# Three score banks instead of two in rows 4 to 6, with projections and turned maxima moved into the maxima's bank pairs

**Profiler page.** How to read it: one execution, slowest core, us unless ns; L and a number is a source line. 1 busy time by engine, 2 the same in 40 slices (tenths; PEclk the granted TensorE clock), 3 DMA queues, 4 the chain that set the end, 5 groups by cost and what they waited for, 6 DMA issues and landing times.

```text
span 559.2 us, 13121 instructions
## 1 busy us (share of the span) xinstructions
PE 483.9 (87%) x4823; PEld 282.9 (51%) x4823; DVE 418.4 (75%) x861; ACT 343.2 (61%) x648; POOL 268.5 (48%) x471
## 2 busy tenths in 40 slices
PE   1999997668877897887798987989999999898897
PEld 1456563222333443443343443447999999644454
DVE  4888748999989989879999776674666666786452
ACT  3456563135767577576468676566666666775873
POOL 3796752335736548446448889740200000066750
PEclk9999999555979999899799898999999999999999
DMA  8899986834424345243225558754645442457651
GB/s 257 288 219 261 308 286 218 301 117 134 124 70 144 96 146 143 83 138 115 77 83 173 173 198 273 272 162 117 142 133 112 98 105 59 132 174 221 198 168 38
DMA packets 97958, 91.62 MB, mean 164 GB/s; under 512 B 30855, under 2 KB 88967, under 8 KB 97887
## 3 DMA queue, kind: packets, MB, share of 16 engines
q1 hardware_dynamic: 88856, 72.56, 43.3%
q0 software_dynamic: 5152, 14.53, 8.6%
q10 hardware_dynamic: 3888, 3.70, 2.3%
HBM read 43.92 MB, written 40.50 MB: 151 GB/s over the span
## 4 chain that ended last, share of the span: by engine, by line
PE 60%; DVE 23%; ACT 7%; DMA 3%; issue 3%; POOL 3%; SPq 0%; DVEq 0%; POOLq 0%; ACTq 0%
PE ps L1485 11%; DVE mx L1066 10%; PE ps L1596 9%; PE ps L1351 9%; PE ps L1586 6%; PE ps L1465 6%; ACT pr_all L963 4%; PE ps L1513 4%; PE ps L1587 3%; DVE mx L1061 3%; PE ps L1388 3%; PE ps L1495 2%; PE ps L1382 2%; PE ps L1460 1%; PE ps L1502 1%
## 5 line engine op out<-in xcount | busy, mean ns | idle before, releaser
L963 ACT ACTIVATE pr_all<-ps 128x512 f32<-128x512 f32 x320 | 177.5, 598 | 90.3 <-PE ps L1465 87.9
L1066 DVE TENSOR_REDUCE mx<-ps 128x2 f32<-128x768 f32 (+1 forms) x192 | 157.3, 864 | 9.5 <-PE ps L1388 7.8
L1465 PE MATMUL ps<-qs,ks 64*128 64x512 f16 (+3 forms) x512 | 108.6, 315 | 18.6 <-ACT pr_all L963 15.6
L775 POOL TENSOR_SCALAR_AFFINE_SELECT pr_all<-pr_all 128x256 f32<-128x256 f32 (+1 forms) x168 | 70.6, 448 | 87.7 <-ACT pr_all L963 87.2
L1485 PE MATMUL ps<-pr_all,vt 128*17 128x512 f32 (+1 forms) x992 | 84.3, 459 | 0.2 <-DVE yqp L1115 0.2
L1388 PE MATMUL ps<-ks,qs 64*128 64x384 f16 (+3 forms) x512 | 80.9, 335 | 0.0
L1382 PE MATMUL ps<-step,pick 64*128 64x128 bf16 (+1 forms) x640 | 59.0, 223 | 22.2 <-DVE mx L1066 17.5
L1465 PEld LDWEIGHTS ps<-qs,ks 64*128 64x128 f16 x512 | 35.7, 97 | 57.3 <-ACT pr_all L963 40.3
L814 POOL DMA_INDIRECT w_low<-sorted_results,pos x16 | 15.3, 958 | 98.7 <-SPq L567 91.5
L1382 PEld LDWEIGHTS ps<-step,pick 64*128 64x128 bf16 x640 | 29.9, 98 | 60.1 <-DVE mx L1066 31.3
L1596 PE MATMUL ps<-vt,pr_all 128*128 x312 | 57.5, 273 | 0.9 <-DVE pr_all L1266 0.7
(11 more groups left out here) (222 smaller groups left out, 912.4 us busy)
## 6 DMA issues: line engine op xcount, KB each, us to landing
qs<-q_parts SPq DMA_DIRECT2D x64, 100.0 KB
ks<-k_parts SPq DMA_DIRECT2D x64, 96.0 KB
sorted_rows<-ecmp POOLq DMA_DIRECT2D x10, 512.0 KB, 6.4
sorted_results<-pr_all SPq DMA_DIRECT2D x39, 128.0 KB, 2.0
k_parts<-pr_all SPq DMA_DIRECT2D x16, 256.0 KB, 2.8
q_parts<-pr_all SPq DMA_DIRECT2D x16, 256.0 KB, 2.8
w_h<-in_L_ffn_W_dram SPq DMA_DIRECT2D x16, 256.0 KB, 3.6
w_l<-in_L_ffn_W_dram SPq DMA_DIRECT2D x16, 256.0 KB, 3.2
```

Source lines behind the costliest of these rows:

```text
L775: pool.affine_select(out=v, in_=v, compare_op=ALU.is_ge, fill=0.0, base=0, pattern=[[0, blocks], [1, P]], channel_multiplier=-1).then_inc( ...
L963: act.activation(dst, src, ACT.Exp, scale=SCORE).then_inc(exp_made, 1)
L1066: last = dve.tensor_reduce(mx[:, n1 % 2, :, 2 * g + c, t], ps[:, 2 * (u % 2):2 * (u % 2) + 2, c0:c0 + w], AX, ALU.max)
L1465: last = pe.matmul(dst[:, c0:c0 + w], ks[rows, p, 2 * g + i, t * P:(t + 1) * P], qs[rows, p, 2 * g + i, t * P:S], start=not masked, stop=T ...
```

**Starting point.**

- time, median of 3 runs: 559.16 us (558.36 to 560.61)
- the profiled execution's own time: 560.92 us
- its span in the profile: 559.2 us
- TensorE matmul busy: 483.9 us, 87%
- VectorE busy: 418.4 us, 75%
- ScalarE busy: 343.2 us, 61%
- GpSimd busy: 268.5 us, 48%
- exponentials (L963), 320 of 598 ns: 177.5 us; ScalarE idle before them 90.3 us
- maxima (L1066), 192 of 864 ns: 157.3 us

**Reference program.**

```python
xn = _layernorm(x)
kqv = xn @ W_kqv + b_kqv                          # k, q, v: 16 heads of 16
attn = q @ k.T / sqrt(16) + slopes * tril(j - i)  # -1e30 where j > i
y = softmax(attn) @ v
attention = y @ W_proj + b_proj
probs = softmax(xn @ Wg)                          # top 512 tokens of each expert, then one expert per token
moe = weight * (gelu(xn @ W1[e]) @ W2[e])
out = x + attention + moe
```

**Patch.** From row 4 to row 6 the scores go round banks 7, 4 and 5, so that a score waits for the exponential three slots before it and not two. Bank 7 is then no longer free for guests: in these rows the four projections of the row before are made two and two in one of the bank pairs of the maxima, at slots 22 and 23 and at slots 34 and 35, and the transpose of the maxima takes a pair too. A list made ahead (`IN_TURN`) says who has which pair after whom, and each waits for the one before it in that pair. The copy of a group's values out of bank 6 by ScalarE comes one slot later from row 4 on. Row 7 uses the same four score banks in another order.

```diff
--- before.py
+++ after.py
@@ -88,7 +88,11 @@
 SELECTS = 7
 
 V_LAST = SLOTS_ROW * (B - 1)
-LAST_BANKS = (4, 5, 0, 1)
+THREE = 4
+V_THREE = SLOTS_ROW * THREE
+THREE_BANKS = (7, 4, 5)
+LAST_BANKS = (0, 1, 4, 5)
+assert (V_LAST - V_THREE) % len(THREE_BANKS) == 0
 
 STEPS = [(0, u) for u in (1, 6, 12, 18, 24, 29, 34)] + [(n, u) for n in (1, 2) for u in (2, 8, 14, 20)]
 at_slot = lambda n, u: (n + u // SLOTS_ROW, u % SLOTS_ROW // NSJ, u % NSJ)
@@ -102,6 +106,8 @@
 
 PROJECT = {(2, 1): 0, (2, 5): 1, (3, 3): 2, (3, 6): 3}
 RESIDUAL = {(2, 2): 0, (2, 6): 1, (3, 4): 2, (3, 7): 3}
+PROJECT_THREE = {(2, 2): 0, (2, 3): 1, (3, 4): 2, (3, 5): 3}
+RESIDUAL_THREE = {(2, 3): 0, (2, 4): 1, (3, 5): 2, (3, 6): 3}
 PROJECT_LAST = {(1, 8): 0, (2, 1): 1, (2, 4): 2, (2, 8): 3}
 RESIDUAL_LAST = {(1, 9): 0, (2, 2): 1, (2, 5): 2, (2, 9): 3}
 PROJECT_ROUTED = {(2, 5): 0, (2, 9): 1, (3, 3): 2, (3, 6): 3}
@@ -121,7 +127,8 @@
             GROUPS - 5: (5, 7, 7, 12, 15, 14),
             GROUPS - 4: (4, 6, 6, 11, 0, 0),
             GROUPS - 3: (4, 6, 6, 11, 14, 13),
-            GROUPS - 2: (3, 5, 5, 9, 0, 0)}.get(y, (5, 7, 7, 10, 13, 13) if y % 2 else (6, 8, 8, 11, 0, 0))
+            GROUPS - 2: (3, 5, 5, 9, 0, 0)}.get(y, (5, 7, 7 + (y >= NG * THREE), 10, 13, 13) if y % 2
+                                                else (6, 8, 8 + (y >= NG * THREE), 11, 0, 0))
         if y == G_SPLIT - 1:
             continue
         pieces[own_ + first], pieces[own_ + second], copies[own_ + copy] = (y, (0,)), (y, (1, 2, 3)), y
@@ -144,6 +151,23 @@
 HIGH_BY_ACT = 28
 GATHERS_AT = {at_slot(SPLIT, 2 * t + 6): t for t in range(NT)}
 ADD_MOE_AT = {at_slot(SPLIT, 2 * t + 15): t for t in range(NT)}
+
+
+def pairs_in_turn():
+    turn = [("unit", u) for u in range(NU * NG)]
+    for n in range(B - 1):
+        for u in range(SLOTS_ROW):
+            at_ = u // NSJ, u % NSJ
+            turn += [("unit", NU * NG + m) for m in UNITS_AT(n, u)]
+            if n >= THREE and u == TURN:
+                turn.append(("turned", n + 1))
+            if n >= THREE and at_ in PROJECT_THREE and PROJECT_THREE[at_] % 2 == 0:
+                turn.append(("sum", 2 * (n - 1) + PROJECT_THREE[at_] // 2))
+    return turn
+
+
+IN_TURN = pairs_in_turn()
+PLACE_OF = {item: i for i, item in enumerate(IN_TURN)}
 RES_BY = lambda n, u: TB * (n - 1) + len([1 for g, k in RESIDUAL if NSJ * g + k < u]) if n else 0
 
 
@@ -346,9 +370,21 @@
                 eng.wait_ge(signal, value)
 
         def score_bank(v):
+            if v < V_THREE:
+                return bank[4 + v % 2]
             if v < V_LAST:
-                return bank[4 + v % 2]
+                return bank[THREE_BANKS[(v - V_THREE) % len(THREE_BANKS)]]
             return bank[LAST_BANKS[(v - V_LAST) % len(LAST_BANKS)]]
+
+        def pair_of(kind, i):
+            p = 2 * (PLACE_OF[kind, i] % 2)
+            return ps[:, p:p + 2, :]
+
+        def sum_bank(n, t):
+            return pair_of("sum", 2 * n + t // 2)[:, t % 2, 0:E] if THREE <= n + 1 < B - 1 else bank[7][:, 0:E]
+
+        def turned_max(n1):
+            return pair_of("turned", n1)[0:HALF, 0, 0:P] if n1 > THREE else bank[7][0:HALF, 256:256 + P]
 
         def y_bank(y):
             return bank[6] if y < AWAY or y == GROUPS - 1 else bank[2]
@@ -1059,12 +1095,11 @@
                 if k == NU - 1:
 
                     last = dve.tensor_reduce(mx[:, n1 % 2, :, 2 * g:2 * g + 2, 1],
-                                             ps[:, 2 * (u % 2):2 * (u % 2) + 2, :].rearrange("p e (c n) -> p e c n", c=2),
+                                             pair_of("unit", u).rearrange("p e (c n) -> p e c n", c=2),
                                              AX, ALU.max)
                 for c, t in UNITS[k][:0 if k == NU - 1 else None]:
                     w = P * (t + 1)
-                    last = dve.tensor_reduce(mx[:, n1 % 2, :, 2 * g + c, t], ps[:, 2 * (u % 2):2 * (u % 2) + 2, c0:c0 + w],
-                                             AX, ALU.max)
+                    last = dve.tensor_reduce(mx[:, n1 % 2, :, 2 * g + c, t], pair_of("unit", u)[:, :, c0:c0 + w], AX, ALU.max)
                     c0 += w
                 last.then_inc(max_made, 1)
 
@@ -1100,7 +1135,7 @@
                 dve.wait_ge(ct_made, n1 + 1)
                 if n1 >= 1:
                     dve.wait_ge(c_in[(n1 - 1) % 2], 64 * ((n1 - 1) // 2 + 1))
-                v = bank[7][0:HALF, 256:256 + P]
+                v = turned_max(n1)
                 mark(dve.tensor_scalar(cc[:, 0, :], v, -1.0 / SHIFT, None, ALU.mult))
                 dve.scalar_tensor_tensor(out=cc[:, 1, :], in0=v, scalar=-1.0 / SHIFT, in1=cc[:, 0, :],
                                          op0=ALU.mult, op1=ALU.subtract).then_inc(c_made, 1)
@@ -1304,9 +1339,10 @@
                         u = NSJ * g + k
                         if n < B - 1 and u == TURN + 1:
                             make_shift(n + 1)
-                        places = RESIDUAL_LAST if n == B - 1 else RESIDUAL_ROUTED if n == ROUTED else RESIDUAL
+                        places = RESIDUAL_LAST if n == B - 1 else RESIDUAL_THREE if n >= THREE else \
+                            RESIDUAL_ROUTED if n == ROUTED else RESIDUAL
                         if n > 0 and (g, k) in places:
-                            residual(n - 1, places[g, k], bank[7][:, 0:E])
+                            residual(n - 1, places[g, k], sum_bank(n - 1, places[g, k]))
                         if (n, g, k) in TAKE_AT:
                             bisect_take(TAKE_AT[n, g, k])
                         for m in UNITS_AT(n, u):
@@ -1367,17 +1403,28 @@
             pe.wait_ge(wl_made, 4 * EC)
             own_half = lambda e: slice(HALF * e, HALF * (e + 1))
 
+            def wait_for_pair(kind, i):
+                if PLACE_OF[kind, i] < 2:
+                    return
+                held_by, j = IN_TURN[PLACE_OF[kind, i] - 2]
+                if held_by == "unit":
+                    pe.wait_ge(max_made, j + 1)
+                elif held_by == "turned":
+                    pe.wait_ge(c_made, j + 1)
+                else:
+                    pe.wait_ge(xadd_made, 2 * (j + 1))
+
             def max_unit(n1, g, k):
                 u = NU * (NG * n1 + g) + k
-                p1 = n1 % 2
+                p1, both = n1 % 2, pair_of("unit", u)
                 if k == 0:
                     pe.wait_ge(grp_in[p1][g], 64 * (n1 // 2 + 1))
-                after(pe, max_made, u - 1)
+                wait_for_pair("unit", u)
                 ends = [P * (t + 1) for _, t in UNITS[k]]
                 total, step = sum(ends), ends[-1]
                 for h in range(2):
                     for e in range(2):
-                        dst = bank[2 * (u % 2) + e][:, total - step * len(ends):total].rearrange("p (a n) -> p a n", n=step)
+                        dst = both[:, e, total - step * len(ends):total].rearrange("p (a n) -> p a n", n=step)
                         c0 = step - P + HALF * h
                         pe.matmul(dst[:, :, c0:c0 + HALF], pick64[own_half(e), h, :],
                                   step64[own_half(e), None, :].broadcast_to([HALF, len(ends), HALF]),
@@ -1385,7 +1432,7 @@
                 c0 = 0
                 for (i, t), w in zip(UNITS[k], ends):
                     for e in range(2):
-                        last = pe.matmul(bank[2 * (u % 2) + e][:, c0:c0 + w], qs[own_half(e), p1, 2 * g + i, P * t:P * (t + 1)],
+                        last = pe.matmul(both[:, e, c0:c0 + w], qs[own_half(e), p1, 2 * g + i, P * t:P * (t + 1)],
                                          ks[own_half(e), p1, 2 * g + i, 0:w], start=False, stop=True, skip_group_check=True)
                     c0 += w
                 last.then_inc(sm_made, 1)
@@ -1443,12 +1490,16 @@
                 rows = own_half(e)
                 if g == 0 and k == 0:
                     pe.wait_ge(c_in[p], 64 * (n // 2 + 1))
-                if v in (NSJ * G_SPLIT, NSJ * G_SPLIT + 1):
-                    pe.wait_ge(ob_made, WORK - 2 + v % 2)
-                if v < V_LAST + 2:
+                if v == NSJ * G_SPLIT:
+                    pe.wait_ge(ob_made, WORK - 1)
+                if v < V_THREE:
                     after(pe, exp_made, v - 1)
+                elif v < V_LAST:
+                    pe.wait_ge(exp_made, v - len(THREE_BANKS) + 1)
                 elif v >= V_LAST + len(LAST_BANKS):
                     pe.wait_ge(exp_made, v - len(LAST_BANKS) + 1)
+                elif v >= V_LAST + 2:
+                    pe.wait_ge(exp_made, V_LAST)
                 dst, c0 = score_bank(v), 0
                 masked = n >= MASKED
                 if masked:
@@ -1504,7 +1555,7 @@
 
             def turn_max(n1):
                 pe.wait_ge(max_made, NU * NG * (n1 + 1))
-                pe.transpose(bank[7][0:HALF, 256:256 + P], mx[:, n1 % 2].rearrange("p e c t -> p (e c t)"),
+                pe.transpose(turned_max(n1), mx[:, n1 % 2].rearrange("p e c t -> p (e c t)"),
```

(29 more changed lines are left out.)

**Effect.** The edit cost 1.4% of the run time.

The changed kernel takes 566.59 us (median, 565.68 to 569.44), the kernel before on the same chip 559.88 us (558.36 to 561.52): a ratio of 1.0143, 95% interval 1.0102 to 1.0184 (the two medians alone give 1.012). It is slower by about 7 us. The profiled execution took 566.47 us, its span is 564.7 us at a mean granted clock of 0.934 (before 559.2 us, 0.936).

What follows compares the result with a forecast made beforehand. The prediction took no engine as full by itself in the changed rows; the hand-over of two score banks between TensorE and ScalarE cost the time. It summed 559.2 - 7 + 2 = 554.2 us, range 548.5 to 560 us.

Steps and rivals of the forecast that it cites:

- Some 7 us would be won from TensorE's waits before scores: Rows 4 to 6: the third score bank wins about two thirds of TensorE's 10.2 us idle before scores, 7 us.
- The guests would cost 2 us: Bank pairs of the maxima: a third of the nine guests cost 0.6 us each, about 2 us.
- GpSimd, nearly full in rows 4 and 5, would make its masks the next wait: Rows 4 and 5: GpSimd, busy 44.53 of 50 us, has little room to follow; no separate size given.
- the sum: Whole kernel: 559.2 us before, less 7 us won before scores, plus 2 us for guests, gives 554.2 us.
- The way to the slow side: Nine guests each stop TensorE up to 1.6 us, 14.4 against 10.2 us won: 563.4 us; chance of slower 0.14.
- The range, 548.5 to 560 us,: Whole kernel: predicted time between 548.5 and 560 us, around 554.2 us.

**Why the prediction was wrong.**

The main cause of the loss: **the third bank moved VectorE and GpSimd against each other, in work that the change doesn't touch.** Group 0 of row 4 got shorter by 0.7 us with the third bank (7.1 us, against 7.8 us before and with the guests alone), and behind it a conversion of 128x5 numbers on VectorE came to stand behind GpSimd's mask and four additions and took 3.38 us instead of 0.17; a maximum behind it made TensorE wait 4.7 us, where it waited 1.3 us with the conversion taken out. A second profile of the change shows the same 3.38 us. Two runs show the price. With the conversion taken out, the changed kernel took 560.71 us, a ratio to the kernel before of 1.0036 (1.0001 to 1.0072) where the change itself has 1.0143. With the conversion kept and only GpSimd's additions moved half a group later, it took 561.27 us, a ratio of 1.0038 (1.0005 to 1.0071), and the conversion 0.64 us. Either way about 1.1 of the 1.4% are gone.

- *Some 7 us would be won from TensorE's waits before scores.* The wait fell by about that: TensorE's idle time before scores went from 18.6 to 12.5 us, and to 12.8 and 11.9 us with the conversion out and with the additions moved. The step that failed is that idle time taken from one wait is time won. The idle time before the maxima's matmuls rose from 22.2 to 31.1 us, and still to 28.0 (+5.8) and 29.7 us (+7.5) in those two kernels: TensorE came earlier to a unit whose bank pair VectorE had not emptied. Row 6 shows it without any such conversion and at a granted clock of 1.00 throughout: the 4.2 us of waiting before scores went, 3.0 us before the maxima came, ScalarE waited 13.2 us for scores and not 9.3, and the row took 36.1 us, not 35.3. Row 4 without the conversion took 39.8 us, before 39.9. So next to nothing of the 7 us came out as time.
- *The guests would cost 2 us (a third of nine, 0.6 us each).* Not far off as far as it can be seen, but spread otherwise. With two score banks and the guests alone, the idle time before the maxima was 3.3 us above the kernel before. At a granted clock of 1.00 groups 2 and 3 of row 4 took 21.7 us with them and 20.6 before, but 20.7 when the transposed maxima stayed in bank 7; row 6 took 35.3 us with and without guests. So one guest of row 4, the transposed maxima, cost about 1 us, and those of row 6 nothing that shows. What all cost in the kernel's time isn't settled: four executions from 557.2 to 566.9 us.
- *GpSimd, nearly full in rows 4 and 5, would make its masks the next wait.* It did not: from 290 to 368 us no wait for a mask is left in the changed kernel, and GpSimd itself waited 9.9 us for exponentials against 6.8 before. It mattered in another way, by holding a VectorE instruction still. That is the term that the sum lacked: 3.2 us in group 1 of row 4 by the profiles, and some 6 us, about 1.1%, by the times with the conversion taken out.
- *The way to the slow side was that every guest stops TensorE for 1.6 us, 563.4 us.* The side was right and the cause was not: the largest wait, 4.7 us, stands in a group of row 4 that has no guest, and it is about three times the longest that the trace of before had shown there (1.6 us). That the kernel got slower was foreseen as a possibility, but not by this way.
- *The range, 548.5 to 560 us,* was drawn around waits that were in the trace. It had no room for a new meeting of engines, which no row of the kernel before showed as a wait: there the conversion ended 0.6 us before the additions began.

What is left, about 0.4% with the conversion out of the way, is explained in part only. Not all of it need belong to the change: two kernels with none of it, in which only VectorE's list in row 4 was shifted a little, were 0.3% slower as well. In both profiles of the change, and in that without the conversion, group 3 of row 5 took 4 us more than before, in the one with the additions moved 0.9 us more. There TensorE's granted clock differs. The windows of that group (the third number from the end is the granted clock), first of the changed kernel, then of the run with the additions moved:

```profile
362.00:382.00 20.00, 17.36 (x162) 8.67 (x159) 11.30 (x19) 10.49 (x18) 8.52 (x15) 0.83 0.49 141
```

```profile
356.00:376.00 20.00, 17.36 (x194) 8.59 (x189) 12.73 (x21) 11.71 (x22) 10.16 (x18) 1.00 0.61 182
```

The same four matmuls of a projection, in the same two kernels, and in the first the wait ahead of them:

```profile
368.38 0.29 PE L1429 MATMUL ps<-step,pick 64*128 64x64 bf16 x4 [0.80 <-DVE mx L1102]
...
371.03 2.07 PE L1564 MATMUL ps<-wp,yqp 128*128 128x256 f32 x4
```

```profile
364.33 1.13 PE L1566 MATMUL ps<-wp,yqp 128*128 128x256 f32 x4
```

2.07 us against 1.13 is about the ratio of TensorE's two levels, 1.2 and 2.4 GHz. A wait of 0.80 us for the pair behind the turned maxima stands in both kernels, so the wait alone doesn't decide it. The long conversion goes with a low clock. In the 10 us in which TensorE stood still for the maximum the granted clock was 0.67 and 0.68 in the two profiles of the change, and 0.83 at the same place with the conversion out and with the additions moved. Over whole executions it was 0.930 to 0.939 in all eleven of the change and 0.933 to 0.948 in the ten without the conversion. At nearly the same clock the two kernels lie about 3 us apart (seven executions of the change at 0.933 and 0.934 took 565.31 to 566.70 us, four without the conversion at 0.933 to 0.936 took 562.25 to 563.46), while their medians lie 6 us apart. So about 3 of the 6 us are the wait itself, as far as executions on different chips can tell, and the rest goes with the clock. Whether the wait also brings on the low clock of row 5 is not isolated by any run.

**What to carry to other kernels.**

A deeper buffer between two engines can move a wait and not remove it, as here: look up what the freed engine runs into next, here the maxima's bank pairs, and price that wait with the new buffer in place. An engine that runs earlier also shifts the work that follows it against all other work; where VectorE's copies or casts pass close to stretches of GpSimd (0.6 us apart here), a meeting can cost more than the change brings. Before a change is thrown away for such a loss, take the small instruction out, here by letting the reduction write whole numbers itself, and measure again.

**What the runs showed that was not expected.**

- The conversion was held through five instructions of GpSimd, not one. In the changed kernel it was issued at 299.98 us, 0.01 us behind the start of the last mask, and got through only after the fourth addition, which follow without a gap; the second profile shows the same distance. Issued 0.14 us behind the start of that mask (the kernel before with one small operation twice), it was let through at the mask's end. What decides between the two is open, and no kernel without the third bank showed the long hold. The page "SBUF — State Buffer" of the Trainium skill, section "Who interferes with whom", speaks of the pair being held for the whole instruction; here the trace shows a longer hold.
- VectorE's maxima, which read PSUM, were not slowed by the same additions: 1.23 us in the kernel before at 302.36 us, under the mask and the additions, and 1.23 us elsewhere. The same section of the Trainium skill's page says that such reductions don't contend with GpSimd; the trace agrees.
- Two small shifts of VectorE's list in the kernel before came with 0.3% more time each (ratios 1.0030, 1.0003 to 1.0058, for the conversion a slot later; 1.0032, 1.0005 to 1.0059, for one operation of 0.3 us more). Yet row 4, where the shifts are, took 39.85 and 39.65 us in their profiles against 39.85 before. Where the 0.3% come from is open, and a difference of that size between two kernels need not be the edit's own cost.
